# A transformer block on one core: two heads side by side in a bank for the narrow attention slots

## The diff under test

Slots of one or two query blocks (`NARROW = 2`) now take two of the three banks at once. TensorE waits until both are free and issues four matmuls; the two heads of one row half go into the left and right half of one bank. ScalarE makes two activations, each over two heads. The planner knows such a slot as one step with j = 3, and two of its constants change. `bank_use` now counts banks instead of steps; `st_use` numbers the score steps' signals.

The late loads go out in six parts, one behind each stored half of groups 10 to 12. The store of the reciprocals moves from "rc" to a new step "rs" one half group later. In the third stage GpSimd does the reciprocal deviation of the second norm ahead of the product for chunk c + 2, not behind it.

```diff
+NARROW = 2
-    KEEP_ACT, KEEP_DVE, KEEP_PV, KEEP_TURN, FULL, WHOLE = 1000, 1000, 600, 500, 3000, 20000
+    KEEP_ACT, KEEP_DVE, KEEP_PV, KEEP_TURN, FULL, WHOLE = 1000, 1500, 900, 500, 3000, 20000
         if st < groups * ns * hg and st // hg < pv + RING and st // hg // ns in rows:
-            could.append((max(bank[banks % 3], rows[st // hg // ns]), "st"))
+            both = slots[st // hg % ns][2] <= NARROW
+            could.append((max(bank[banks % 3], bank[(banks + 1) % 3] if both else 0, rows[st // hg // ns]), "st"))
...
+            if w <= NARROW:
+                pe = max(pe, *half_free) + 2 * w * COLS + ISSUE
+                room = pv_end.get(q - RING, 0) + PE_ACT
+                for k in range(2):
+                    act = max(act, pe + PE_ACT, room) + EXP[0] + 2 * w * EXP[1]
+                    bank[(banks + k) % 3] = act + EXP_END + ACT_PE
+                order.append(("st", q // ns, q % ns, hg - 1))
...
+            order.insert(order.index(("oC", NG * (b + 1) + 1, 0)) + 1, ("rs", b))
+        for k in range(2 * (1 + KC)):
+            order.insert(order.index(("oC", 2 * NG + 2 + k // 2, k % 2)) + 1, ("xl", k // (1 + KC), k % (1 + KC)))
...
+            def load_x_part(c, par, part):
+                if part == 0:
+                    sp.dma_start(x_sb[par][:], x_tiles[:, bass.ds(c * TILES, TILES), :]).then_inc(xa_loaded[par], 16)
+                    return
                 sp.wait_ge(recip_stored[c // 2 % 2], 16 * (c // 4 + 1))
...
-                elif step[0] == "rc":
+                elif step[0] == "rs":
                     store_recips(step[1])
-                    if step[1] == 1:
-                        load_xa(0, 0)
-                        load_xa(1, 1)
+                elif step[0] == "xl":
+                    load_x_part(step[1], step[1], step[2])
...
+                if has_prev:
+                    inverse_deviation(1, ln2_step, c - 1)
                 if c + 2 < NCH:
                     scale_attn(c + 2)
-                if has_prev:
-                    inverse_deviation(1, ln2_step, c - 1)
...
-                act.wait_ge(st_ready, HG * (NS * n + s) + j + 1)
-                if j == 0:
+                tile = probs[(NS * n + s) % RING]
+                act.wait_ge(st_ready, st_use[step] + 1)
+                if j == 0 or w <= NARROW * P:
                     act.wait_ge(pv_done, NS * n + s + 1)
+                if w <= NARROW * P:
+                    tile = tile[:].rearrange("k (p i) q -> k i p q", i=2)
+                    for i in range(2):
+                        if i:
+                            act.wait_ge(st_ready, st_use[step] + 2)
+                        act.activation(tile[:, i, :, 0:w],
+                                       ps[:, 4 + (use + i) % 3, :].rearrange("k (p q) -> k p q", p=2)[:, :, 0:w], ACT.Exp,
+                                       scale=scale_of_batch).then_inc(exp_done, 1)
+                    return
...
-                pe.wait_ge(exp_done, use + 1)
+                pe.wait_ge(exp_done, use + banks_of(step))
+                if w <= NARROW:
+                    for p in range(2):
+                        for i in range(2):
+                            rows = slice(i * SIDE, i * SIDE + ROWS_M)
+                            last = pe.matmul(ps[:, 4 + (use + i) % 3, p * CH // 2:p * CH // 2 + w * P],
+                                             k_stack[n % NG][rows, p, tile_cols(kt)],
+                                             q_stack[n % NG][rows, p, q0:q0 + w * P], start=True, stop=True)
+                            if p == 1:
+                                last.then_inc(st_ready, 1)
+                    return
```

More of the change, by code:

```diff
@@ L23 @@
 from contextlib import ExitStack
+import itertools
 import concourse.bass as bass
@@ L87, in attention_order @@
             w = slots[q % ns][2]
+            if w <= NARROW:
[5 more added lines that the diff above has]
+                order.append(("st", q // ns, q % ns, hg - 1))
+                ready[q] = act + EXP_END + ACT_PE
+                if q % ns in diagonal:
+                    pool = max(pool, act + EXP_END + ACT_POOL) + CAUSAL
+                    ready[q] = pool + POOL_PE
+                st, banks = st + hg, banks + 2
+                half_free = [pe, pe]
+                continue
             half_free[j % 2] = max(pe, half_free[j % 2]) + w * COLS
@@ L434, in block_kernel, with banks_of @@
                 order.insert(order.index(("oC", NG * (b + 1), half)) + 1, (kind, b))
-        bank_use = {step: n for n, step in enumerate(s for s in order if s[0] in ("st", "mT"))}
+            order.insert(order.index(("oC", NG * (b + 1) + 1, 0)) + 1, ("rs", b))
+        for k in range(2 * (1 + KC)):
+            order.insert(order.index(("oC", 2 * NG + 2 + k // 2, k % 2)) + 1, ("xl", k // (1 + KC), k % (1 + KC)))
+        def banks_of(step):
+            return 2 if step[0] == "st" and slots[step[2]][2] <= NARROW else 1
+        bank_steps = [step for step in order if step[0] in ("st", "mT")]
+        bank_use = dict(zip(bank_steps, itertools.accumulate((banks_of(step) for step in bank_steps), initial=0)))
+        st_steps = [step for step in bank_steps if step[0] == "st"]
+        st_use = dict(zip(st_steps, itertools.accumulate((banks_of(step) for step in st_steps), initial=0)))
         pair_use = {("max", 0, u): u for u in range(NU)}
@@ L446, in qkv_bank, with exps_done @@
             return 4 + (6 * c + n) % 4
-        BANK_USES = GROUPS * (NE + 1)
+        BANK_USES = sum(banks_of(step) for step in bank_steps)
+        def exps_done(n, s):
+            step = ("st", n, s, HG - 1)
+            return 3 + bank_use[step] + banks_of(step)
         block = ctx.enter_context(nc.Block())
@@ L534, in _ @@
                 chunk_a(c)
-            def load_xa(c, par):
-                sp.dma_start(x_sb[par][:], x_tiles[:, bass.ds(c * TILES, TILES), :]).then_inc(xa_loaded[par], 16)
+            def load_x_part(c, par, part):
+                if part == 0:
+                    sp.dma_start(x_sb[par][:], x_tiles[:, bass.ds(c * TILES, TILES), :]).then_inc(xa_loaded[par], 16)
+                    return
                 sp.wait_ge(recip_stored[c // 2 % 2], 16 * (c // 4 + 1))
-                for kc in range(KC):
-                    heads, cols = slice(kc * H // KC, (kc + 1) * H // KC), slice(c * CH, (c + 1) * CH)
-                    sp.dma_start(a_t[par][:, kc, :], a_heads[heads, 0:DH, cols]).then_inc(a_loaded[par], 16)
-                    sp.dma_start(recips[par][:, kc, :], r_dram[heads, cols].unsqueeze(1).to_broadcast([H // KC, DH, CH])
-                                 ).then_inc(a_loaded[par], 16)
+                kc, cols = part - 1, slice(c * CH, (c + 1) * CH)
+                heads = slice(kc * H // KC, (kc + 1) * H // KC)
+                sp.dma_start(a_t[par][:, kc, :], a_heads[heads, 0:DH, cols]).then_inc(a_loaded[par], 16)
+                sp.dma_start(recips[par][:, kc, :], r_dram[heads, cols].unsqueeze(1).to_broadcast([H // KC, DH, CH])
+                             ).then_inc(a_loaded[par], 16)
             def load_sums(b):
@@ L586, in load_behind @@
                 sp.wait_ge(y_done, 2 * c + 2)
-                load_xa(c + 2, par)
+                for part in range(1 + KC):
+                    load_x_part(c + 2, par, part)
             def store_out(c, par):
@@ L790, in exponential @@
                 use = bank_use[step]
[L791 to L792 removed]
+                tile = probs[(NS * n + s) % RING]
+                act.wait_ge(st_ready, st_use[step] + 1)
+                if j == 0 or w <= NARROW * P:
                     act.wait_ge(pv_done, NS * n + s + 1)
[L794 removed]
+                if w <= NARROW * P:
[7 more added lines that the diff above has]
+                    return
+                act.activation(tile[:, j, 0:w], ps[:, 4 + use % 3, 0:w], ACT.Exp,
                                scale=scale_of_batch).then_inc(exp_done, 1)
```

5 lines of the change are left out of this document (2 added, 3 removed).

## The computation

```python
qkv = x @ W_qkv.T                                # 16 heads of 16
scores = einsum('bhqd,bhkd->bhqk', q, k) / sqrt(16)
scores = where(tril, scores, -inf)               # causal
a = softmax(scores) @ v
x = layernorm(x + a @ W_proj.T)
h = silu(x @ wg.T) * (x @ wu.T)                  # 256 -> 768
x = layernorm(x + h @ wd.T)
```

## Baseline

| | us |
|---|---|
| three runs, median | 1380.93 |
| lowest, highest | 1380.51, 1383.27 |
| profiled execution, own time | 1380.63 |
| its span | 1378.7 |
| TensorE busy, share of span | 1275.2, 92% |
| VectorE | 1084.8, 79% |
| ScalarE | 901.9, 65% |
| GpSimd | 381.6, 28% |

### Profiler output for the unedited kernel

How to read it: one execution, slowest core, us unless ns; L and a number is a source line. 1 busy time by engine, 2 the same in 40 slices (tenths; PEclk the granted TensorE clock), 3 DMA queues, 4 the chain that set the end, 5 groups by cost and what they waited for, 6 DMA issues and landing times.

```text
span 1378.7 us, 28894 instructions
## 1 busy us (share of the span) xinstructions
PE 1275.2 (92%) x11348; PEld 596.8 (43%) x11348; DVE 1084.8 (79%) x1526; ACT 901.9 (65%) x1990; POOL 381.6 (28%) x464
## 2 busy tenths in 40 slices
PE   4999989999998999999999999999899898989897
PEld 2655533333332333333333333333256555555554
DVE  5678689998896889888898889887166776767766
ACT  2655568888886878888888888887733343423333
POOL 3000012122221122132221221212145454545544
PEclk7999999999998999999999999999999999999999
DMA  5898512213125112223122132220021323232221
GB/s 198 247 280 254 169 55 69 72 52 93 48 71 158 55 49 81 62 55 91 48 71 74 49 90 56 64 58 18 32 88 62 118 67 105 79 92 92 70 69 46
DMA packets 130295, 124.37 MB, mean 90 GB/s; under 512 B 47456, under 2 KB 101216, under 8 KB 130160
## 3 DMA queue, kind: packets, MB, share of 16 engines
q1 hardware_dynamic: 130160, 122.54, 29.8%
HBM read 71.04 MB, written 50.86 MB: 88 GB/s over the span
## 4 chain that ended last, share of the span: by engine, by line
PE 76%; ACT 10%; DVE 8%; issue 5%; DMA 1%; SPq 0%; POOL 0%; DVEq 0%; POOLq 0%; ACTq 0%
PE ps L1265 20%; PE ps L1248 14%; PE ps L1330 12%; PE ps L1178 7%; ACT probs L794 6%; PE ps L1282 5%; PE ps L1161 5%; PE ps L1343 5%; PE ps L1183 3%; PE ps L1205 2%; DVE row_max L925 2%; ACT o_sb L800 2%; PE ps L1315 1%; ACT x_hi_rows L817 1%; DVE z_sb L1053 1%
## 5 line engine op out<-in xcount | busy, mean ns | idle before, releaser
L794 ACT ACTIVATE probs<-ps 128x512 f32<-128x512 f32 (+3 forms) x1536 | 644.1, 500 | 143.9 <-PE ps L1248 138.3
L925 DVE TENSOR_REDUCE row_max<-ps 128x2 f32<-128x1024 f32 (+1 forms) x512 | 571.9, 1154 | 66.0 <-PE ps L1183 46.6
L1248 PE MATMUL ps<-q_stack,k_stack 50*128 50x512 f16 (+3 forms) x1536 | 376.6, 331 | 20.2 <-DMA q_stack<-max_rows 7.6
L673 POOL TENSOR_SCALAR_AFFINE_SELECT probs<-probs 128x512 f32<-128x512 f32 x256 | 162.4, 634 | 654.2 <-ACT probs L794 654.2
L1265 PE MATMUL ps<-probs,v_ones 128*32 128x512 f32 (+3 forms) x3072 | 331.0, 503 | 8.2 <-ACT o_sb L800 5.1
L1178 PE MATMUL ps<-k_stack,q_stack 48*128 48x512 f16 (+3 forms) x1536 | 280.2, 331 | 4.5 <-DVE row_max L925 4.1
L1248 PEld LDWEIGHTS ps<-q_stack,k_stack 50*128 50x128 f16 x1536 | 118.2, 93 | 247.2 <-ACT probs L794 195.3
L828 ACT ACTIVATE silu<-ps 128x512 f32<-128x512 f32 x96 | 57.3, 597 | 216.3 <-PE ps L1330 216.3
L701 POOL TENSOR_TENSOR h_lo<-h_sb,h_hi 128x512 f16<-128x512 f32 x96 | 119.2, 1248 | 192.0 <-ACT h_hi L836 192.0
L1178 PEld LDWEIGHTS ps<-k_stack,q_stack 48*128 48x128 f16 x1536 | 82.3, 93 | 149.7 <-issue 57.5
L922 DVE TENSOR_REDUCE row_max<-ps 128x4 f32<-128x1024 f32 (+1 forms) x128 | 122.0, 953 | 22.6 <-PE ps L1183 21.1
(11 more groups left out here) (122 smaller groups left out, 1321.2 us busy)
## 6 DMA issues: line engine op xcount, KB each, us to landing
x_sb<-in_L_attn_x SPq DMA_DIRECT2D x32, 512.0 KB, 5.2
qk_parts<-parts SPq DMA_DIRECT2D x64, 256.0 KB, 3.6
attn_t<-o_sb SPq DMA_DIRECT2D x64, 256.0 KB, 2.3
q_stack<-qk_parts SPq DMA_DIRECT2D x192, 64.0 KB, 2.3
k_stack<-qk_parts SPq DMA_DIRECT2D x192, 64.0 KB, 2.3
v_rows<-v_sb SPq DMA_DIRECT2D x16, 512.0 KB, 3.2
v_flat<-v_rows SPq DMA_DIRECT2D x32, 256.0 KB, 3.3
v_sb<-attn_t SPq DMA_DIRECT2D x32, 256.0 KB
```

Source lines behind the costliest of these rows:

```text
L673: pool.affine_select(out=tile, in_=tile, compare_op=ALU.is_ge, fill=0.0, base=0, pattern=[[0, HG], [1, P]], channel_multiplier=-1).then_in ...
L794: act.activation(probs[(NS * n + s) % RING][:, j, 0:w], ps[:, 4 + use % 3, 0:w], ACT.Exp, scale=scale_of_batch).then_inc(exp_done, 1)
L925: dve.tensor_reduce(row_max[:, half, :, p, qt], banks[:, :, 0:w], AX.X, ALU.max).then_inc(s_free, 1)
L1248: pe.matmul(ps[:, 4 + use % 3, 0:w * P], k_stack[n % NG][rows, p, tile_cols(kt)], q_stack[n % NG][rows, p, q0:q0 + w * P], start=True, sto ...
```

## A guess before measuring

It took attention to be a coupled loop of TensorE, VectorE and ScalarE, not one full engine. 1380.6 - 25.6 (narrow slots) - 7.8 (late loads) - 2.2 (first product) + 0 (third-stage product) = 1345.0 us, range 1305 to 1382.

## Measured

The edit saved 1.4% of the run time.

| | before | after |
|---|---|---|
| median of the runs, us | 1380.72 | 1360.75 |
| lowest to highest | 1380.48 to 1383.27 | 1354.22 to 1368.87 |
| profiled execution, own time | 1380.63 | 1357.08 |
| its span | 1378.7 | 1354.6 |

The ratio of the runs is 0.9859, with a 95% interval from 0.9824 to 0.9893: 1.4% faster, 20 us, where 36 were forecast. The runs of the changed kernel lie 15 us apart, those of the old one 3. Of the changed kernel the execution of 1354.2 us had a mean granted clock of 0.984, that of 1368.9 us one of 0.972.

The account below looks back on a forecast made before the run.

Parts of the forecast that it names:

- The late loads: Attention: loads issued in six parts leave no queue standing at the maxima; -7.8 us, bounds -8 and -4.
- The narrow slots, beat: Attention: merging narrow slots' exponentials takes 0.8 us off each of 32 groups, near ScalarE's own saving; -25.6 us.
- My own sign against it: Attention: the forecast is wrong if ScalarE's waits for scores grow by more than 1 us a group.
- bound of 22.5 us for a full VectorE: Attention, good side: VectorE's 22.05 us of work and some 0.5 of waits, 2.3 us less a group.
- ScalarE's busy time: Attention: 256 exponentials fewer, 0.86 us less ScalarE work a group, 27.5 us over 32 groups.
- What an order alone is worth: Attention: the planner's two other constants only reorder work, worth 1.08 us a group either way.
- The first product in attention: GpSimd's product that caught VectorE's combination of maxima: half of the 4.50 us loss goes, -2.2 us, bounds 0 and -4.5.
- The product in the third stage: Feed-forward: swapping GpSimd's product and power gives 0, as the product blocks VectorE's applies; within 0.25 us a chunk.
- Rival C: Feed-forward: the product does not block VectorE, every chunk takes 20.94 us; 38 us less, 1307 us; chance 0.07.
- Rival B: Attention: narrow slots give nothing, as TensorE and VectorE set the beat; about 1371 us; chance 0.18.
- Rival D: Attention: narrow slots wait for two free banks behind values products, 0.8 us more a group; 1396 us; chance 0.13.
- Rival E: Attention: VectorE becomes the bound, 2.3 us less a group; 1297 us; chance 0.08.

Follow-up runs that it names:

- the best order: The changed kernel with its planner taking the row maxima to arrive 3700 ns after their copy, not 2700: 1331.74 us, ratio 0.9655.

## Looking back

### Why the prediction was right, and where it was not

The time lay in the range, 16 us above the forecast. The range, 1305 to 1382, was wide enough to take in two of the rivals, so that alone says little. In the profiled pair 24.1 us of span came of the 35.6 forecast. Of the missing 11.5, the late waits are 7.6, the first two groups 2.9 and the start 0.5; the beat and the end of attention gave 2.8 less than forecast, and the first product 2.3 more.

- **The narrow slots, beat.** Forecast 0.8 us less a group, 25.6 us. The undisturbed beat fell by 0.62 us and the stretch after the last copy by 4.6: 18.2 + 4.6 = 22.8 us. That the size fits is in part luck, for the two constants changed along with the slots. With the old constants on both sides the narrow slots gave 1369.9 - 1357.4 = 12.5 us; with the new ones 38, since these cost wide slots 29 us and narrow ones about 3, which is within the spread. With the new constants and the maxima due later narrow slots have a beat of 23.51, 1.3 us a group less than before. My own sign against it did not come: ScalarE's waits for scores grew from 138.3 to 146.6 us, 0.26 a group, and those before narrow exponentials shrank from 73.7 to 50.5. The forecast's bound of 22.5 us for a full VectorE was not reached.
- **ScalarE's busy time.** The exponentials went from 644.1 to 618.2 us (overlaps counted once), 25.9 less, and the whole engine from 901.9 to 873.3, 28.6 less. I had worked out 27.5 from the rows. The estimate from the Trainium skill ("ScalarE: Activation LUTs", what it says of the ACTIVATE itself under "What ACT_TABLE_LOAD costs") was 24; the trace lies between the two and does not decide.
- **The step that failed** is the wait for the maxima rows, which I put at nothing. I worked out the narrow slots' term from ScalarE's busy time and the hand-over of banks, and my sign says "no wait of TensorE for the maxima rows over 1 us"; I did not ask which DMA the new plan brings close to its reader. It moved the first score of a group from 7.3 to 3.9 us behind the copy of the maxima, against four loads that need 2.4 us to be issued and then have to land. The narrow slots in the plan did this and not the two constants: with narrow slots and the old constants the first score also stands 3.9 us behind the copy, with wide slots and the new constants 8.2. The waits were 10.4 us (1.48 at most), and taking them away in the same order gave 15, of which 4.5 lie in the first two groups, where the clock differs. The late waits, 7.6 us over the beat, are most of the 11.5 that are missing; the first two groups' 2.9 us are not shown to belong to this step (54.8 us in the old order, with the loads alone).
- **The order.** "What an order alone is worth", 1.08 us a group either way, held as a bound: the new constants cost wide slots 29 / 32 = 0.9 us a group, and the later due time of the maxima gave narrow ones as much. That it came out near nothing in the changed kernel is no merit of the forecast.
- **The late loads.** -7.8 forecast; the group is back at the beat, both in the changed kernel and with the loads alone. Shown, for the loads and the moved store together.
- **The first product in attention.** Half of 4.5 us taken; all of it came. The loads alone shifted the phase enough. That was luck of the phase and not a cure: the product still stands there, and with the loads alone the combination passed it by 1.4 us. In the kernel with the old constants it was caught again, for 0.98 us from 492.55, beside a product from 491.15.
- **The product in the third stage.** Forecast 0 because product and applies exclude each other, ends unchanged. The stage keeps 383.6 us, the applies take 3.40 us, and putting the order back changed it by 0.7 us. Here the mechanism and the size were right. Rival C (1307 us) fell, but most of its 38 us are there to be had: with the product out of the applies' way the same stage gave back 32, its clock loss included. By the Trainium skill ("SBUF — State Buffer", the two separate sides) whichever starts first holds the pair for its whole instruction; here the product started at 1138.15 and the applies at 1138.22, and the first apply took up to 2435 ns (in 13 chunks) against 402 as a rule. The trace agrees.
- **Rival B** (nothing from the narrow slots) is out by the old constants' 1369.9 to 1357.4. **Rival D** is out: narrow slots were faster than wide ones with either pair of constants. **Rival E** was not reached: VectorE at 93% in the best order.

**Open:** that the "instruction" packets make the maxima rows late is read from the coincidence in time and was not tested by a run. It holds for every late group of both profiles of the changed kernel, from 688.64 in the one and from 664.88 in the other, and in four of the first profile's a packet of the maxima rows starts within 0.02 us of the other's end. The trace does not tell which of the 16 DMA engines a packet is on. The granted clock is no rival in the first profile (1.00 from 500 to 900).

### What to carry to other kernels

When a planner or a constant reorders work, look for the shortest distance between a small DMA's issue and its first reader, before and after, and compare it with the longest landing that the trace shows; with a distance that just suffices, every late landing is a wait. Look at the other DMA queues in the same stretch too, not only at one's own loads. When two engines exclude each other, swapping the two operations gained nothing here; look for a gap of the one in which the other has nothing of that kind to do, and split the operation until it fits.

### What the runs showed of the hardware

VectorE's apply (less the mean, times the reciprocal deviation) from SBUF to SBUF stood for the whole of GpSimd's multiplication beside it: 3.40 us for four applies against 1.38, and 1.38 again once they were apart. Its batch statistics (405 to 428 ns) and the products that read one operand from PSUM (L1115, 671 to 693 ns) took the same whether GpSimd was busy or not.

A 16 KB packet of kind "instruction" beside four 4 KB loads went with a landing 1.0 to 1.9 us later, or with an issue 0.3 to 0.9 us longer (the changed kernel, eleven groups from 688.64 on).

In the third stage a longer idle time of TensorE in each chunk, 1.98 us and not 0.20 or 1.29, went with stretches of 3.4 us at a granted clock of 0.50, which lengthened five of 13 chunks by 1.7 us each.

GpSimd's first product of the kernel is preceded by 6.7 to 8.9 us in which it does nothing that the profile shows, in every kernel.
